# An LSTM beside a mixture of experts: products of x made in the early steps, and routing spread over more steps and two engines

**Trace summary.** The page is one execution under the profiler, slowest core; times in us unless marked ns, Lnnn a source line. Parts: engine busy times, 40 slices in busy tenths (PEclk is TensorE's granted clock), DMA queues, the critical chain, the costliest instruction groups (busy, mean ns, idle before and its releaser), DMA issues.

```text
span 442.2 us, 14647 instructions
## 1 busy us (share of the span) xinstructions
PE 366.5 (83%) x5523; PEld 321.8 (73%) x5523; DVE 321.5 (73%) x1283; ACT 216.3 (49%) x628; POOL 148.0 (33%) x238
## 2 busy tenths in 40 slices
PE   3766765777767798999998799999987998999991
PEld 2545554556655687999987689988976988999991
DVE  6588777897887488777689887688788644654483
ACT  2243435745766455666653456654645442444430
POOL 5010010012663002720573066274003736700561
PEclk9999999995955699999999999999999998999996
DMA  5572480091104012552443233334313525644221
GB/s 157 187 208 87 135 202 2 15 285 36 38 34 110 2 26 64 113 94 67 90 80 80 55 103 98 75 83 102 84 44 62 150 66 105 145 102 73 62 73 54
DMA packets 79901, 40.36 MB, mean 91 GB/s; under 512 B 36915, under 2 KB 76503, under 8 KB 79834
## 3 DMA queue, kind: packets, MB, share of 16 engines
q1 hardware_dynamic: 75706, 31.04, 29.5%
q0 software_dynamic: 3840, 7.87, 6.4%
q10 hardware_dynamic: 288, 0.52, 0.4%
HBM read 11.37 MB, written 19.66 MB: 70 GB/s over the span
## 4 chain that ended last, share of the span: by engine, by line
PE 47%; DVE 29%; ACT 9%; issue 8%; DMA 3%; POOL 3%; POOLq 0%; DVEq 0%; ACTq 0%
PE gate_ps L1001 7%; PE z_ps L1097 5%; PE z_ps L1100 5%; PE z_ps L1104 5%; PE z_ps L1101 5%; PE eo_ps L1135 5%; PE eo_ps L1131 4%; PE eo_ps L1132 4%; DVE h_lo L880 4%; ACT tanh_c L604 4%; DVE uv L919 4%; DVE gates L922 3%; PE gate_ps L961 3%; DVE h_a L927 3%; ACT gates L595 3%
## 5 line engine op out<-in xcount | busy, mean ns | idle before, releaser
L880 DVE SCALAR_TENSOR_TENSOR h_lo<-z_ps,h_hi 128x512 f16<-128x512 f32 x136 | 93.2, 686 | 37.1 <-ACT h_hi L583 36.1
L583 ACT ACTIVATE h_hi<-z_ps 128x512 f16<-128x512 f32 x136 | 80.4, 591 | 62.4 <-PE z_ps L1104 60.8
L1100 PE MATMUL z_ps<-x_parts,w 128*128 128x128 f16 x544 | 101.5, 223 | 0.0
L1104 PE MATMUL z_ps<-x_parts,w 128*128 128x128 f16 x544 | 101.1, 223 | 0.0
L1101 PE MATMUL z_ps<-x_parts,w 128*128 128x128 f16 x544 | 101.1, 223 | 0.0
L1131 PE MATMUL eo_ps<-w,h_hi 128*128 (+1 forms) x544 | 100.9, 222 | 0.0
L1135 PE MATMUL eo_ps<-w,h_lo 128*128 (+1 forms) x544 | 100.7, 222 | 0.2 <-issue 0.2
L1132 PE MATMUL eo_ps<-w,h_hi 128*128 (+1 forms) x544 | 100.6, 221 | 0.0
L1001 PEld LDWEIGHTS gate_ps<-h_a,wh_parts 128*128 128x128 f16 x1016 | 40.7, 100 | 61.7 <-DVE h_a L927 59.8
L1001 PE MATMUL gate_ps<-h_a,wh_parts 128*128 128x32 f16 x1016 | 47.4, 182 | 44.7 <-DVE h_a L927 44.4
L546 POOL DMA_INDIRECT x_sorted<-x_row,place x60 | 59.5, 991 | 56.1 <-DVE place L863 40.0
(11 more groups left out here) (185 smaller groups left out, 696.2 us busy)
## 6 DMA issues: line engine op xcount, KB each, us to landing
eo_sorted<-taken SPq DMA_DIRECT2D x19, 256.0 KB
x_sorted<-zeros SPq DMA_DIRECT2D x3, 1472.0 KB, 8.2
x_all<-in_x_dram SPq DMA_DIRECT2D x32, 64.0 KB
w_raw<-in_L_ffn_ew_dram SPq DMA_DIRECT2D x2, 1024.0 KB, 7.8
x_rows<-x_row SPq DMA_DIRECT2D x8, 256.0 KB, 2.7
out_dram<-x_all SPq DMA_DIRECT2D x32, 64.0 KB
x_sorted<-zeros SPq DMA_DIRECT2D x1, 1216.0 KB, 12.2
hs<-in_L_ffn_ew_dram SPq DMA_DIRECT2D x4, 256.0 KB, 4.1
```

Source lines behind the costliest of these rows:

```text
L583: nc.scalar.activation(h_hi[u % H_SLOTS][:, :], z_ps[u % Z_SLOTS][:, :], ACT.Relu).then_inc(s_relu, 1)
L880: nc.vector.scalar_tensor_tensor(h_lo[u % H_SLOTS][:, :], z_ps[u % Z_SLOTS][:, :], 0.0, h_hi[u % H_SLOTS][:, :], ALU.max, ALU.subtract).th ...
L1100: nc.tensor.matmul(out_k, w1[0][k][:, e, :], parts[:, 0, cols], start=False, stop=False, skip_group_check=True)
L1104: last = nc.tensor.matmul(out_k, w1[1][k][:, e, :], parts[:, 0, cols], start=False, stop=(k == KT - 1), skip_group_check=True)
```

**Timings so far.**

| | before |
|---|---|
| runs | 440.6, 443.63, 444.79 us; median 443.63 |
| profiled execution: its own time / span | 444.35 / 442.2 us |
| busy PE / PEld / DVE / ACT / POOL | 366.5 / 321.8 / 321.5 / 216.3 / 148.0 us |
| DMA in all | 40.36 MB, mean 91 GB/s |
| TensorE's LSTM matmuls (L1001) waiting for h_a, 178 to 335 us | 6.2 us in 8 waits |
| gate activations (one per LSTM step) begun from 24 to 36 / 200 to 220 us | 6 / 9 |
| mean ns: ReLU 128x512 (L583) / h_lo (L880) / one half of a product of x (L961) | 591 / 686 / 360 |

**Task.**

```python
# x: (32, 128, 128); cond: (32, 128)
xW = einsum('ntd,dk->tnk', x, Wx) + b            # input part of the gates, all 128 steps
def step(h, c, xw_t):                            # 128 steps, each needs the h before
    a = xw_t + h @ Wh
    i, f, o = sigmoid(a[:, :H]), sigmoid(a[:, H:2*H]), sigmoid(a[:, 2*H:3*H])
    c = f * c + i * tanh(a[:, 3*H:])
    return o * tanh(c), c
flat = rmsnorm(hs) * norm_weight                 # 4096 tokens of 128
shared = relu(flat @ sw1 + sb1) @ sw2 + sb2
probs = sigmoid(flat @ router_w.T)               # 8 experts
scores, idx = top_k(probs, 2)
comb = one_hot(idx) * scores / (sum(scores) + 1e-6)
routed = einsum('teo,te->to', relu(flat @ ew1 + eb1) @ ew2 + eb2, comb)
out = x + shared + routed
```

**Change tried.**

1. Products of x. Groups 0 and 1 are still primed directly. For groups 2 to 25 (in steps 2 to 25) and 26 to 31 (in steps 47 to 52), one group per step: TensorE transposes x into `z_ps[0]`, ScalarE copies it, TensorE sums bias and four products into `eo_ps`, and ScalarE copies the 128x512 result to SBUF (`take`). Groups 2 and 3 stay in the two `ring` tiles; the others are stored to DRAM, 256 KB each, from two `stage` tiles, and fetched into `ring` again. In every third step of a group ScalarE copies the next group's tile into its gate bank.
2. The loads of w2, of the bias rows and of the later x are issued between steps 4 and 21 and no longer all ahead of step 0.
3. Routing. A half of a chunk is compared as soon as its tokens are there; the product with the tie mask `before` and the sum are Pool's, DVE ranks them afterwards. The chain behind it is spread: places of chunks 1 to 3 are ready in step end+8 (end+6 before), those of chunk 0 in end+6 as before; the shares come last. The numbers of the steps that hold units stay as they are.

```diff
+FIRST_EARLY, FIRST_PAUSE = 2, 26
+PAUSE = 47
+STAGES, RING = 2, 2
+def early_step(g):
+    return g if g < FIRST_PAUSE else PAUSE + g - FIRST_PAUSE
+def kept(g):
+    return g < FIRST_EARLY + RING
+def fills_bank(s):
     g = s // GS + 1
-    return (g, s % GS) if g < G else None
+    return g if s % GS == 2 and FIRST_EARLY <= g < G else None
+def fetch_step(g):
+    return max(GS * (g - 1 - RING) + 3, early_step(g) + 4)
...
 # Plan
-            self.compare[c] = end + 2
-            self.count[c] = end + (5 if late else 6)
-            at = self.count[c]
+            quick = c == 0
+            self.rank[c] = end + (3 if quick else 4)
+            self.count[c] = end + 5
+            self.sort[c] = end + (5 if quick else 6)
+            self.place[c] = end + (6 if quick else 8)
+            at = self.place[c]
...
 # sync, in each step
+                g = early_take(s)                      # the group of step s - 2
+                if g is not None and not kept(g):
+                    sp.wait_ge(s_early_taken, g - FIRST_EARLY + 1)
+                    sp.dma_start(x_part[g], stage[g % STAGES][:, :]).then_inc(s_stage[g % STAGES], 16)
+                for g in range(FIRST_EARLY + RING, G):
+                    if fetch_step(g) == s:
...
+                        sp.dma_start(ring[g % RING][:, :], x_part[g]).then_inc(s_ring[g % RING], 16)
+                later_loads(s)
...
 # gpsimd
+            def sift(c, h):
...
+                pool.wait_ge(s_pairs, done + 2)
+                nc.gpsimd.tensor_tensor(same, same, before[:, :, :].unsqueeze(1).broadcast_to([128, n, E, E]), ALU.mult).then_inc(s_pairs, 1)
+                pool.wait_ge(s_pairs, done + 3)
+                nc.gpsimd.tensor_tensor(more, more, same, ALU.add).then_inc(s_pairs, 1)
...
 # scalar, in each step
+                g = early_take(s)
+                if g is not None:
+                    act.wait_ge(s_early, g - FIRST_EARLY + 1)
...
+                    nc.scalar.copy(into[:, :], eo_ps[g % 2][:, :]).then_inc(s_early_taken, 1)
+                g = early_turn(s)
+                if g is not None:
...
+                    nc.scalar.copy(x_t[g % 2][:, :], z_ps[0][:, 0:128]).then_inc(s_early_x, 1)
...
-                g = turns_x(s)
+                g = fills_bank(s)
                 if g is not None:
...
-                    nc.scalar.copy(x_t[g % 2][:, :], misc_ps[:, 0:128]).then_inc(s_misc_read, 1)
+                    act.wait_ge(s_gates_act, GS * (g - 1))
+                    nc.scalar.copy(gate_ps[g % 2][:, :], ring[g % RING][:, :]).then_inc(s_bank, 1)
...
 # vector: compare of a half, before the rank
+                    nc.vector.tensor_tensor(more, other, own, ALU.is_gt).then_inc(s_pairs, 1)
+                    nc.vector.tensor_tensor(same, other, own, ALU.is_equal).then_inc(s_pairs, 1)
...
 # tensor
+            def early(s):
...
+                g = early_turn(s)
+                if g is not None:
...
+                    nc.tensor.transpose(z_ps[0][:, 0:128], x_all[:, g, :], ident[:, :]).then_inc(s_early_turned, 1)
+                g = early_product(s)                   # the group of step s - 1
+                if g is not None:
...
+                    start_bank(eo_ps[g % 2])
+                    pe.wait_ge(s_early_x, g - FIRST_EARLY + 1)
+                    add_x(eo_ps[g % 2], g).then_inc(s_early, 1)
...
-                if has_step(s) and primes(s) is not None:
-                    g, k = primes(s)
...
-                        start_bank(g)
-                    add_x(g, k)
```

More of the change, by code:

```diff
@@ L99, in chunk_of, with halves, half_there @@
     return max(c for c in range(NC) if first_group(c) <= g)
+def halves(c):
+    n = DENSE if c == NC else CHUNKS[c]
+    return (first_group(c), n // 2), (first_group(c) + n // 2, n - n // 2)
+def half_there(c, h):
+    first, n = halves(c)[h]
+    return GS * (first + n) + 2
 class Quad:
@@ L185, with units_before @@
 PLAN = Plan()
+def units_before(s):
+    return sum(at < s for at in PLAN.unit_at)
 def has_step(s):
@@ L194, in turns_rows, with early_turn, early_product, early_take @@
     return s // GS - 1 if s % GS == 0 and 0 < s <= T else None
[L197 to L202, removed]
+FIRST_EARLY, FIRST_PAUSE = 2, 26
[3 more added lines that the diff above has]
+    return g if g < FIRST_PAUSE else PAUSE + g - FIRST_PAUSE
+def early_turn(s):
+    found = [g for g in range(FIRST_EARLY, G) if early_step(g) == s]
+    return found[0] if found else None
+def early_product(s):
+    return early_turn(s - 1)
+def early_take(s):
+    return early_turn(s - 2)
+def kept(g):
+    return g < FIRST_EARLY + RING
+def fills_bank(s):
     g = s // GS + 1
-    return (g, s % GS) if g < G else None
+    return g if s % GS == 2 and FIRST_EARLY <= g < G else None
+def fetch_step(g):
+    return max(GS * (g - 1 - RING) + 3, early_step(g) + 4)
+assert not any(PAUSE - 1 <= s <= PAUSE + G - FIRST_PAUSE for s in PLAN.unit_at)
 class Uses:
@@ L271, in adaln_ffn_kernel @@
         wx_raw, wh_raw = sb("wx_raw", [D, GATES * D]), sb("wh_raw", [D, GATES * D])
+        stage = [wx_raw, wh_raw]
+        ring = [sb(f"ring{i}", [D, GATES * D]) for i in range(RING)]
         wx, wh = sb("wx", [D, GATES * D]), sb("wh", [D, GATES * D])
@@ L370, in adaln_ffn_kernel @@
         x_rows = nc.dram_tensor("x_rows", (G * 128, 2 * D), F16, kind="Internal").ap()
+        x_part = [nc.dram_tensor(f"x_part{g}", (D, GATES * D), F32, kind="Internal").ap() for g in range(G)]
         eo_sorted = [nc.dram_tensor(f"eo_sorted{i}", (tiles(i) * 128, D), F32, kind="Internal").ap() for i in range(NC)]
@@ L382, in adaln_ffn_kernel @@
         s_gate_row, s_params, s_rw = sem("gate_bias_row"), sem("params_copied"), sem("rw_step")
+        s_early_turned, s_early_x, s_early, s_early_taken, s_bank = (sem(n) for n in (
+            "early_turned", "early_x_copied", "early_product", "early_taken", "bank_filled"))
+        s_stage = [sem(f"stage_dma{i}") for i in range(STAGES)]
+        s_ring = [sem(f"ring_dma{i}") for i in range(RING)]
         s_zero_c, s_xt01 = sem("cell_zeroed"), sem("first_x_copied")
@@ L406, in adaln_ffn_kernel, with staged_before, fetched_before @@
         UNITS = 9
-        ROUTE = 21
+        ROUTE, PAIRS = 18, 8
+        def staged_before(slot, g):
+            return sum(i % STAGES == slot and not kept(i) for i in range(FIRST_EARLY, g))
+        def fetched_before(slot, g):
+            return sum(i % RING == slot and not kept(i) for i in range(FIRST_EARLY, g))
         block = ctx.enter_context(nc.Block())
@@ L436, in _, with load_w2, load_b1 @@
             load_x(3)
-            for p in range(3):
+            load_x(4)
+            sp.wait_ge(s_consts, 2)
+            def load_w2(e):
+                sp.dma_start(w2_raw(slice(e, e + 1))[:, 0, :, :],
+                             (sw2 if e == SHARED else ew2[e]).rearrange("(k p) o -> p k o", p=128)).then_inc(s_w2_in, 16)
+            def load_b1(p):
                 rows = slice(32 * p, 32 * p + KT)
@@ L443, in _, with later_loads @@
                 sp.dma_start(b_raw[row, ROW_B2 + SHARED, :], sb2.rearrange("(a m) -> a m", a=1)).then_inc(s_rows_in, 16)
[L444 to L450, removed]
-            for s in range(PLAN.end):
+            def later_loads(s):
+                if 4 <= s < 8:
+                    if s == 4:
+                        load_w2(SHARED)
+                    load_w2(2 * (s - 4))
+                    load_w2(2 * (s - 4) + 1)
+                if 8 <= s < 12:
+                    load_group(16 + 2 * (s - 8), 5)
+                    load_group(17 + 2 * (s - 8), 5)
+                if 12 <= s < 18:
+                    (load_b2 if s % 2 else load_b1)((s - 12) // 2)
+                if 18 <= s < 22:
+                    load_group(24 + 2 * (s - 18), 6)
+                    load_group(25 + 2 * (s - 18), 6)
+            for s in range(PLAN.end):
+                g = early_take(s)
[4 more added lines that the diff above has]
+                    if fetch_step(g) == s:
+                        sp.wait_ge(s_stage[g % STAGES], 16 * staged_before(g % STAGES, max(i + 1 for i in range(FIRST_EARLY, G) if early_step(i) + 2 <= s)))
+                        sp.wait_ge(s_bank, g - RING - FIRST_EARLY + 1)
+                        sp.dma_start(ring[g % RING][:, :], x_part[g]).then_inc(s_ring[g % RING], 16)
+                later_loads(s)
                 if s in ZERO_AT:
@@ L536, in _ @@
                     nc.gpsimd.tensor_tensor(rms[:, g:g + 1], sum_eps[:, g:g + 1], minus_half[:, :], ALU.pow).then_inc(s_rms, 1)
+                for c in range(NC + 1):
+                    for h in range(2):
+                        if half_there(c, h) == s:
+                            sift(c, h)
                 for g in range(FIRST_DENSE):
@@ L788, in prepare, with compare, rank_half @@
                     nc.vector.scalar_tensor_tensor(b_raw[:, part, :], part_mid[j % 2][:, 0:n, :], below[:, 1:2], b_raw[:, part, :], ALU.mult, ALU.add).then_inc(s_part[j], 1)
+            def compare(c, h, at):
```

(87 more changed lines are left out.)

100 lines of the change are left out of this document (63 added, 37 removed).

**Forecast.** TensorE was taken to bound most of steps 54 to 127, its LSTM matmuls queuing behind the expert unit and a product of x. Sum: 443.6 - 19 - 2 + 16 - 2 + 3 = about 440 us; predicted 439.5, range 424 to 456.

**Outcome.** Change in run time: +6.5%.

| | before | after |
|---|---|---|
| median, us | 442.12 (440.54 to 444.79, 4 runs) | 471.24 (470.17 to 471.99, 4 runs) |
| ratio, 95% interval | | 1.065 (1.058 to 1.072) |
| span of the profiled execution, us | 442.2 | 469.5 |
| busy PE / DVE / ACT / POOL, us | 366.5 / 321.5 / 216.3 / 148.0 | 365.6 / 322.7 / 241.6 / 160.2 |
| DMA, MB | 40.36 | 55.08 |

The account below looks back on a forecast made before the run.

Parts of the forecast that it names:

- steps 2 to 25: Early steps, each given a transpose, a bias matmul and four products, plus ScalarE copies and 256 KB stores: 16 us lost.
- steps 54 to 126: Most of steps 54 to 127: work leaving TensorE's path gives about 23 us, 19 kept; routing perhaps 2 us more.
- steps 34 to 53: Steps 34 to 53 gain about 2 us, since products of x leave them.
- the spreading of the routing: Routing by halves and with Pool takes perhaps 2 us out of the waits for h_a.
- the pace of half the granted clock: Steps 2 to 25: slow matmuls make about 3.0 us of TensorE work per step, a loss of 1 us each.
- this limit: VectorE and the recurrence are close behind TensorE (early steps without a unit take 2.05 us), so 19 of 23 us kept.
- ScalarE's bank copy fits its idle time: ScalarE's new bank copy, priced by the ReLU at 0.59 us, fits its idle time.
- The tail: Last chunk's places come two steps later, when steps are short, and its scatters are serial on Pool: 3 us lost.

**Why the prediction was wrong.**

Forecast were 439.5 us, with 424 to 456 as the range: about 4 us of gain. The kernel went from 442.1 to 471.2 us. The forecast missed by 31 to 32 us. By stages of the profiled executions, 19.8 us of it lie in steps 54 to 126 (21 us of gain forecast, 1.2 measured), 6.5 in steps 34 to 53, 2.6 in steps 26 to 33 and 2.7 behind the last LSTM step; for steps 2 to 25 the number came out.

**The main cause, not in the forecast: the counts' new step.** The forecast took the spreading of the routing as a gain of 2 us and looked only at how late the places come. It missed that the matmuls of the counts (how many tokens of the chunk come before each one at its expert) were moved from step end+6 to end+5, end being the step behind the chunk's last token, and so into the step where their PSUM bank is still held by the group's rows. VectorE frees the bank behind its whole LSTM step, and TensorE, which runs in order, waits in front of it with a unit and the next LSTM step behind: 13.0 us in four waits. With the counts alone put back one step later, the kernel took 457.3 us instead of 471.2, and the wait was 2.9 us, as against 3.4 before the change. So this one step accounts for 13.9 of the 29 us.

**The second cause, in the forecast but by another mechanism.** The forecast charged 16 us to steps 2 to 25, and they did lose 15.5 us. That the number fits is luck: its chief reason was that TensorE would run the early products at the pace of half the granted clock, 3.0 us of work in each step, and the stores were only named beside it. In most of the steps TensorE did not. In TensorE's timeline of the kernel after, eight records are the four products of one group:

```profile
23.02 1.91 PE L1104 MATMUL eo_ps<-x_t,wx 128*128 128x128 f32 x8
25.44 1.05 PE L1104 MATMUL eo_ps<-x_t,wx 128*128 128x128 f32 x8
27.77 1.06 PE L1104 MATMUL eo_ps<-x_t,wx 128*128 128x128 f32 x8
```

The first two groups took 1.9 us; from the third on it was 1.05, and steps 5 to 9 took 2.02 to 2.18 us against 2.05 before. Of the 24 groups 17 took 1.05 to 1.10 us. The slow pace came back only behind the stalls, in five groups begun at 45 to 48, 55 to 58 and 76 us that took 1.4 to 1.9. Leaving three of four products out made the kernel only 4.5 us faster (466.8 us, the median of two runs 6 us apart). Most of what the steps lost was lost to the stores of the products: 256 KB per step while the weights and x are loaded. From 24 to 45 us they landed in a median of 3.6 and 4.7 us (the two stage tiles), and between 12 and 92 us ScalarE stood 12.5 us before stage tiles that were not yet stored. Cut to a sixteenth of their bytes, the stores let the kernel run in 461.4 us, 9.9 us less, and with the counts moved as well in 445.9. That took 8.4 of the 15.5 us out of steps 2 to 25. Of the 7.1 us left then, 2.4 are in step 14, where ScalarE still waits for a store, 1.6 in steps 3 and 4, with the two slow groups, and 1.0 in step 19, for a reason that stands further down; the rest is spread. Part of it is SyncE's order: its fetch waits for the store issued just before it, and the next store goes out only behind that. With the fetch ahead of the store (and the counts moved) the kernel took 448.8 us instead of 457.3. The Trainium skill says in "DMA: Bandwidth & Descriptors", section "Anatomy of one DMA — SWDGE (gpsimd) path", that a semaphore wait is served on the issuing sequencer, ahead of the dispatch, and not by the DMA engines. The trace agrees: SyncE issued nothing from the store at 33.18 us to the fetch at 37.87. For DMAs on GpSimd's path the same section puts the fixed cost at about 2.0 us, most of it the confirmation that the last byte has landed. The stores here are issued by SyncE and took 2.0 us at the least with their 256 KB included, 2.8 in the median and 6.4 at most; no run here parts the fixed cost from the bytes.

**The gain where a unit fills each step: right mechanism, half the size.** The forecast took 23 us off TensorE's path, kept 19 and added 2 for the routing. With the counts' stall out of the way, steps 54 to 126 fell from 191.4 to 180.7 us, 10.7 in all instead of 21. In the miss of 31 to 32 us this mis-sized term weighs 10.3 us. The median step came down by 0.20 us, from 2.35 to 2.15. The early steps of the kernel before, without a unit, last 2.05 us: that is the recurrence itself, and it is near the floor of the new steps. In TensorE's waits of that stretch (before, 145 to 337 us):

```profile
PE gate_ps L1001 <- DVE h_a L927: 7.1, 10, 1.7
```

and with the counts moved (165 to 346 us):

```profile
PE gate_ps L1171 <- DVE h_a L1070: 13.2, 20, 1.7
```

The wait for h_a grew by 6 us: work taken off TensorE came back as waiting for VectorE. The forecast named this limit but took only 4 us off for it.

Half of these 6 us can come from a cost of the new routing that the forecast did not have. It gave the product with the tie mask and the sum to GpSimd (POOL) and expected 2 us of gain from it. But while GpSimd runs these two passes, VectorE's small operations of the recurrence take longer. In the kernel with the counts moved, step 75:

```profile
218.97 0.22 DVE L1062 SCALAR_TENSOR_TENSOR uv<-gates 128x64 f32<-128x64 f32 x1
219.14 0.73 POOL L627 TENSOR_TENSOR equal<-equal,before 128x256 f32<-128x256 f32 x1 [5.63 <-DVE equal L930]
219.23 0.68 DVE L1065 SCALAR_TENSOR_TENSOR gates<-uv 128x32 f32<-128x32 f32 x1
```

The last of these operations takes 0.19 us in other steps. In the kernel after, this stretching comes to 0.4 to 0.8 us in each of eight steps (19, 35, 47, 59, 75, 91, 107 and 123), 5.2 us in sum, 3.2 of them in steps 54 to 126; the kernel before has none. Steps 19 and 75 are 1.0 us longer than before. No run takes the passes off GpSimd again, so what they cost the whole kernel is not shown.

**Steps 34 to 53: wrong in sign; steps 26 to 33: not in the forecast.** The forecast gave 2 us of gain to steps 34 to 53; they lost 4.5. Steps 26 to 33 lost 2.6 more, 2.4 of them in step 27, where ScalarE waits for a store that took 6.4 us to land. In steps 34 to 46, 4.1 us are the counts of step 37, so without the stall that part gains 2.8. In steps 47 to 53 two groups of early products did meet the slow pace that was feared for steps 2 to 25. The windows of L1104 (from:to, length, PE busy, PEld busy, granted clock, DMA share, GB/s) and the timeline of one group:

```profile
60.00:80.00 20.00, 8.25 (x57) 8.26 (x58) 0.91 0.47 158
...
150.00:158.00 8.00, 3.46 (x16) 3.84 (x16) 0.50 0.21 69
```

```profile
153.70 1.92 PE L1104 MATMUL eo_ps<-x_t,wx 128*128 128x128 f32 x8
```

At a granted clock of 0.50 the four products take 1.92 us and step 48 takes 2.85, where it took 2.04 before. But with one product of four those seven steps still took 18.0 us. Step 48 fell to 2.07 us there, and step 49 rose from 3.11 to 3.92: in it ScalarE waited 1.05 us for `rms` from GpSimd, whose order had the tie mask's two passes and four scatters ahead of it. Step 47 is 0.6 us longer than before by VectorE's stretched operations (0.47 and 0.60 us at 150.6 and 151.1 instead of 0.23 and 0.19). In step 50 ScalarE works without a gap from 160.11 us until it reaches the gates at 161.78: the copy into the stage tile 0.57, the copy of x 0.27, the bank copy 0.60, a cast of the bias rows 0.62. So the forecast's remark that ScalarE's bank copy fits its idle time fails there, by 0.6 us in this step.

**The tail: right mechanism, too small.** The forecast had the last chunk's places two steps later and 3 us lost by it; measured were 5.7. The last chunk's 16 scatters are serial on GpSimd, one every 1.26 us. They began 5.5 us behind the last gate activation instead of 1.5. Besides, GpSimd broke off after two of them for 2.4 us, to wait for the pairs of the two dense groups, a wait that the change put into its order:

```profile
365.30 1.06 POOL L653 DMA_INDIRECT x_sorted<-x_row,place  x1 [0.30 <-issue]
368.77 0.31 POOL L627 TENSOR_TENSOR equal<-equal,before 128x64 f32<-128x64 f32 x1 [2.41 <-DVE equal L930]
369.16 0.32 POOL L629 TENSOR_TENSOR above<-above,equal 128x64 f32<-128x64 f32 x1
369.63 1.01 POOL L653 DMA_INDIRECT x_sorted<-x_row,place  x1 [0.15 <-issue]
```

With the last chunk's places computed in step 126 again, on top of the moved counts, the tail took 105.6 us instead of 110.3, as long as before the change. In that run GpSimd no longer waited for the pairs either, so the two are not held apart.

**The sum.** The three separate savings, 13.9 us (counts), 9.9 us (bytes of the stores) and 4.7 us (tail), come to 28.5 of the 29.1 us. The first two were run together (445.9 us), the third only with the first. That the sum comes so near is no proof that nothing else costs time: the change also brings a gain, 12.0 us in steps 54 to 126 and 2.8 in steps 34 to 46 with the first two out of the way, and losses that none of the three removes use it up (6.6 us in steps 2 to 25, 3.3 in steps 47 to 53, 1.2 in steps 26 to 33).

**What to carry to other kernels.**

When an operation moves to another step, look up who holds its buffer in that step and where in that engine's order the buffer is set free; a wait of an in-order engine costs all that stands behind it, here 2.7 to 4.0 us of waiting in front of matmuls that take 0.3 us. When work is moved to an idle stretch, price what carries its result (stores, fetches and the issuing queue's waits) in that stretch, and not only the engine that computes it. When a helper engine takes work over, look at how long the others' operations take beside it. Where the path that is relieved has a second one 0.3 us behind it, the gain ends there.

**What the runs showed of the hardware that was not expected.**

**Matmul pace and granted clock.** In steps 2 to 25 of the kernel before, the records of a product took 0.31 to 0.35 us each on average, as in the stretch with half the granted clock (0.35), although the granted clock reads 1.00 there; late in that kernel they took 0.21. In the kernel after, with TensorE busier, the same matmuls went from 1.91 us per eight records to 1.05 between 23 and 25 us, at a granted clock that reads 1.00 from 12 to 28 us. So in these first steps the clock row doesn't show at which pace TensorE runs; the duration of one repeated matmul does. Later it does show it: from 36 to 60 us the granted clock reads 0.86, and four of the slow groups lie there.

**The granted clock around a stall.** Windows of TensorE in the kernel after (from:to, length, busy, granted clock, DMA share, GB/s), around the counts' wait of step 61, which ends at 191.37 us:

```profile
186.00:190.00 4.00, 2.25 (x45) 1.00 0.16 48
190.00:198.00 8.00, 6.63 (x101) 0.79 0.20 47
198.00:206.00 8.00, 7.06 (x129) 1.00 0.31 86
```

Behind the wait the unit's matmuls start 0.055 us apart up to 192.04 us and 0.105 apart after it, and the window of 192 to 194 reads 0.52, close to the lower of the two levels (1.2 GHz of 2.4). With the counts moved, 188 to 196 us read 1.00. The other waits don't show it as clearly. Around step 93 the windows read 0.73 (264 to 271 us) and 0.64 (271 to 280), where the kernel before read 1.00 from 250 to 340; but the fall was there already at 268 to 270 us (0.50), behind another gap of TensorE at 264 to 266, and the counts' wait began only at 269.6. With the counts moved the earlier fall stays (0.83 from 256 to 264 us) and is shorter. Around step 125, with a wait of 3.2 us, the clock read 1.00 from 338 to 362 us. So a stall of 3 us was followed by the lower clock in one case and not in another; what part of the 13.9 us is clock is open.
